# Four graph layers on one core: products in TensorE's idle stretches, row tiles shared by two engines, and an earlier start for two heads' scores

## The diff under test

It has three parts.

- `keep_warm(count, var)` issues `count` bf16 products of 128x512 into PSUM bank 0, which nobody reads, optionally after a wait for a given variance. It is called where TensorE has no work: after the first layer's loop, after its output product, ahead of each `turn_h`, and around the third layer's norms.
- Of the eight row tiles of `hn`, ScalarE writes tiles 2, 3 and 7, and VectorE the other five, as (x - mean) * rstd. Relu is taken later: by ScalarE in its copy of the transposes, and in the third layer's residual by VectorE as max(hn, 0) + bufc.
- `scores0(u)` waits for one clip of the last step ahead of heads 0 and 1, and for the second clip ahead of heads 2 and 3. Before, it waited for both ahead of all four.

```diff
--- before.py
+++ after.py
@@ -64,6 +64,7 @@
     return sum(masked_late(k) for k in range(n))
 
 
+SCALAR_NORMS = (2, 3, 7)
 SHIFT, GTOP, QTOP = 40.0, 75.0, 110.0
 FAR = QTOP + SHIFT
 MAKER1 = "VVGV" "VGVV" "GVVG" "VGVV" "GVGV" "VGVG" "VVGV" "VGVV"
@@ -229,7 +230,8 @@
         ln_var = signal("ln_var", 1 + 2 * 6)
         ln_rstd = signal("ln_rstd", 1 + 2 * 6)
         ln_coef = signal("ln_coef", 1 + 2 * 3)
-        h_tile = signal("h_tile", 4 * NT)
+        h_tile = signal("h_tile", NT + 3 * len(SCALAR_NORMS))
+        h_vec = signal("h_vec", 3 * (NT - len(SCALAR_NORMS)))
         turned = signal("turned", 2 * 6 + 2 * H1 // 2)
         actT = signal("actT", 2 * 6)
         qk_ps = signal("qk_ps", 4)
@@ -479,7 +481,8 @@
                         gp.wait_ge(lifted1.sem, lifted1.at(b, 2 * k + odd + 1))
                         cut1_ready.by(gp.tensor_tensor(tile, tile, mask_t[:, 2 * (n % 4) + odd, :], ALU.mult))
                 inv_root(3)
-                gp.wait_ge(h_tile.sem, h_tile.at(b, 3 * NT))
+                gp.wait_ge(h_tile.sem, h_tile.at(b, NT + 2 * len(SCALAR_NORMS)))
+                gp.wait_ge(h_vec.sem, h_vec.at(b, 2 * (NT - len(SCALAR_NORMS))))
                 add_row(xr, xr, BE2)
                 for u in range(2):
                     gp.wait_ge(resid_ready.sem, resid_ready.at(b, u + 1))
@@ -547,19 +550,24 @@
                                              ps[:, 2 * u:2 * u + 2, :], ACT.Identity, bias=bcol[:, u:u + 1]))
 
             def batch(b, last):
-                def norm_relu(c):
+                def norm(c):
 
                     for g in range(2):
                         act.wait_ge(ln_coef.sem, ln_coef.at(b, 2 * (c + 1) + g))
                         for t in range(g * HT, (g + 1) * HT):
-                            h_tile.by(act.activation(hn[:, t, :], xr[:, t, :], ACT.Relu, bias=shift[:, t:t + 1],
-                                                     scale=rstd[:, t:t + 1]))
+                            if t in SCALAR_NORMS:
+                                h_tile.by(act.activation(hn[:, t, :], xr[:, t, :], ACT.Identity,
+                                                         bias=shift[:, t:t + 1], scale=rstd[:, t:t + 1]))
 
                 def turn_out(dst, event, m):
 
                     for half in range(2):
                         act.wait_ge(turned.sem, turned.at(b, event + half + 1))
-                        actT.by(act.copy(dst[:, half * HALF:(half + 1) * HALF], ps[:, 6 + half, :]))
+                        src, cols = ps[:, 6 + half, :], slice(half * HALF, (half + 1) * HALF)
+                        if m % 2:
+                            actT.by(act.activation(dst[:, cols], src, ACT.Relu))
+                        else:
+                            actT.by(act.copy(dst[:, cols], src))
 
                 def high_parts():
                     for u in range(2):
@@ -580,7 +588,7 @@
                     if n >= H0 and n % H0 == 0:
                         sums_out(n // H0 - 1)
 
-                norm_relu(0)
+                norm(0)
                 turn_out(hT, 2, 1)
                 act.wait_ge(bias1_ready.sem, bias1_ready.at(b, 1))
                 act.wait_ge(rows_ps.sem, rows_ps.at(b, 2))
@@ -627,7 +635,7 @@
                 out1(H1 - 1)
                 turn_out(flat(bufd[:, :, :]), 4, 2)
 
-                norm_relu(1)
+                norm(1)
                 turn_out(hT, 6, 3)
                 high_parts()
                 for u in range(2):
@@ -660,7 +668,7 @@
                                             bias=bcol[:, 2:3]))
                 act.activation(act_tick[0:1, 1:2], neg_half[0:1, 0:1], ACT.Exp)
 
-                norm_relu(2)
+                norm(2)
                 turn_out(hT, 10 + H1, 5)
                 if not last:
                     early_norm(b, 1)
@@ -839,6 +847,10 @@
                         ve.wait_ge(ln_rstd.sem, ln_rstd.at(b, 2 * k + g))
                         ln_coef.by(ve.scalar_tensor_tensor(shift[:, tiles], mv[:, tiles, 0], -1.0,
                                                            rstd[:, tiles], ALU.mult, ALU.mult))
+                        for t in range(g * HT, (g + 1) * HT):
+                            if t not in SCALAR_NORMS:
+                                h_vec.by(ve.tensor_scalar(hn[:, t, :], src[:, t, :], mv[:, t, 0:1], rstd[:, t:t + 1],
+                                                          ALU.subtract, ALU.mult))
 
                 def ln_affine(src, k, ready, gamma, plus, dst, done, before=None):
 
@@ -1098,7 +1110,8 @@
                         half_of(rd, g).unsqueeze(3).broadcast_to([P, HT, H1, DH1]), ALU.mult))
                 for g in range(2):
                     after(marks[g])
-                    marks[g] = mark(ve.tensor_tensor(half_of(bufc, g), half_of(bufc, g), half_of(hn, g), ALU.add))
+                    marks[g] = mark(ve.scalar_tensor_tensor(half_of(bufc, g), half_of(hn, g), 0.0, half_of(bufc, g),
+                                                            ALU.max, ALU.add))
                 ln_affine(bufc, 4, lambda g: after(marks[g]), G1, lambda t: brow[:, BE1, :], bufc, x1_ready.by)
                 ve.wait_ge(plus_row.sem, plus_row.at(b, 4))
                 for g in range(2):
@@ -1208,8 +1221,23 @@
                         if t % 4 == 3:
                             turned.by(ins)
 
+                def keep_warm(count, var=None):
+
+                    if var is not None:
+                        pe.wait_ge(ln_var.sem, ln_var.at(b, var))
+                    for _ in range(count):
+                        pe.matmul(ps[:, 0, :], ident_b[:, :], block_t[:, 0, 0:HALF], start=True, stop=True)
+
                 def turn_h(m):
-                    turn(lambda t: hn[:, t, :], lambda t: pe.wait_ge(h_tile.sem, h_tile.at(b, m * NT + t + 1)))
+                    def normed(t):
+
+                        own = len([k for k in SCALAR_NORMS if k <= t])
+                        if t in SCALAR_NORMS:
+                            pe.wait_ge(h_tile.sem, h_tile.at(b, NT + (m - 1) * len(SCALAR_NORMS) + own))
+                        else:
+                            pe.wait_ge(h_vec.sem, h_vec.at(b, (m - 1) * (NT - len(SCALAR_NORMS)) + t + 1 - own))
+
+                    turn(lambda t: hn[:, t, :], normed)
 
                 def project(bank, lhsT, rhs=hT):
                     for half in range(2):
@@ -1247,9 +1275,9 @@
                 def scores0(u):
 
                     c, half = u // 2, u % 2
-                    if u:
-                        pe.wait_ge(clip_ready.sem, clip_ready.at(b, 2 * u))
                     for h in range(H0):
+                        if u and h % 2 == 0:
+                            pe.wait_ge(clip_ready.sem, clip_ready.at(b, 2 * u - 1 + h // 2))
                         rows = slice(h * DH0, (h + 1) * DH0)
                         ins = pe.matmul(ps[:, h, :], qk0[rows, 1, c * P:(c + 1) * P],
                                         qk0[rows, 0, half * HALF:(half + 1) * HALF], start=True, stop=True)
@@ -1287,11 +1315,15 @@
                     denominators0(u // 2, u % 2)
                     values0(u // 2, u % 2)
 
+                keep_warm(14)
                 pe.wait_ge(ctx0_done.sem, ctx0_done.at(b, 1))
                 rows_of(flat(bufc[:, :, :]), wT[:, 3, :], 4, D, 4,
                         lambda g: pe.wait_ge(ctx0_done.sem, ctx0_done.at(b, g + 1)), lin_ps)
 
 
+                keep_warm(8)
+                keep_warm(18, 2)
+                keep_warm(5, 4)
                 turn_h(1)
                 turned_out(1)(0)
                 turned_out(1)(1)
@@ -1396,6 +1428,8 @@
                         lin_ps.by(ins)
 
 
+                keep_warm(8)
+                keep_warm(5, 6)
                 turn_h(2)
                 pe.wait_ge(actT.sem, actT.at(b, 8))
                 qk_ps.by(project(0, wqkv[:, 0:D]))
@@ -1519,6 +1553,8 @@
                 values2(H1 * NT // 2 - 2)
                 values2(H1 * NT // 2 - 1)
                 turn_context(H1 // 2 - 1)
+                keep_warm(20)
+                keep_warm(12, 8)
                 turn(lambda t: bufc[:, t, :],
                      lambda t: t % HT or pe.wait_ge(x1_ready.sem, x1_ready.at(b, t // HT + 1)))
                 for half in range(2):
@@ -1529,6 +1565,9 @@
                         lambda g: pe.wait_ge(z_out.sem, z_out.at(b, g + 1)), lin_ps)
 
 
+                keep_warm(6)
+                keep_warm(22, 10)
+                keep_warm(5, 12)
                 turn_h(3)
                 lin_ps.by(rows_of(hT, w3cat[:, :], 0, D + 2, 3, turned_out(5)))
                 pe.wait_ge(lin_out.sem, lin_out.at(b, 2))
```

## The program it belongs to

```python
h = relu(layernorm(x)); x = x + L0(h, adj)   # 4 heads of 32, softmax in 8 chunks of 128 columns, Wo, residual, layernorm
h = relu(layernorm(x)); x = x + L1(h, adj)   # 8-head graph attention, e = leaky_relu(src_i + dst_j), W_out
h = relu(layernorm(x)); x = x + L2(h, adj)   # 8 heads of 16, masked softmax, residual, layernorm, FFN 128-128-128, layernorm
h = relu(layernorm(x)); x = x + L3(h, adj)   # 1-head graph attention, leaky_relu, softmax, elu
```

```python
scores = clip(q @ k.T / sqrt(32), -10, 10)
scores = where(mask == 0, -10, scores)
attn = softmax(scores, axis=-1)              # within each chunk of 128 columns
```

## The kernel as it stood

| what | before |
|---|---|
| median of 3 runs | 3160.14 us (3159.39 to 3162.66) |
| the profiled execution, its own time | 3154.98 us |
| its span | 3153.2 us |
| TensorE matmuls, busy share of the span | 77% |
| VectorE / ScalarE / GpSimd, busy share | 71% / 51% / 49% |
| TensorE's mean granted clock (1 is full speed) | 0.879 |
| ScalarE waiting for the shift ahead of the row tiles (`hn`, L555) | 306.2 us in 24 waits |
| third layer's bf16 products of 512 columns (L1447, L1450), distance of starts at granted clock 1.00 | 0.21 to 0.23 us |
| products with `wrow` (L1300) and with `wqkv` (L1216), mean of one instruction | 904 ns and 912 ns |

### Profiler output for the unedited kernel

The page is one execution under the profiler, slowest core; times in us unless marked ns, Lnnn a source line. Parts: engine busy times, 40 slices in busy tenths (PEclk is TensorE's granted clock), DMA queues, the critical chain, the costliest instruction groups (busy, mean ns, idle before and its releaser), DMA issues.

```text
span 3153.2 us, 46596 instructions
## 1 busy us (share of the span) xinstructions
PE 2417.7 (77%) x14429; PEld 1010.7 (32%) x14429; DVE 2238.6 (71%) x6516; ACT 1615.5 (51%) x1805; POOL 1553.9 (49%) x786
## 2 busy tenths in 40 slices
PE   2778966889668887688776897877968779677895
PEld 1233341333423224232242323423333233422334
DVE  4776758767577775778667686676867768577674
ACT  0573625746356453465445654454645646357361
POOL 1463715647246562465525565354743547356371
PEclk9887988879789898889988898988989889898897
DMA  2021000210002100011001010020100210002100
GB/s 81 1 54 36 7 1 11 51 41 1 8 8 48 41 1 8 14 42 41 1 8 41 18 37 1 8 54 17 25 1 8 54 25 18 1 7 47 34 8 7
DMA packets 55349, 72.16 MB, mean 23 GB/s; under 512 B 15472, under 2 KB 34544, under 8 KB 55088
## 3 DMA queue, kind: packets, MB, share of 16 engines
q1 hardware_dynamic: 52016, 65.78, 9.1%
q10 hardware_dynamic: 3072, 3.15, 0.5%
HBM read 10.03 MB, written 4.19 MB: 5 GB/s over the span
## 4 chain that ended last, share of the span: by engine, by line
issue 37%; POOL 30%; PE 20%; DVE 7%; ACT 4%; POOLq 0%; ACTq 0%; DVEq 0%; DMA 0%
POOL maps L497 15%; PE ps L1554 4%; POOL parts L480 4%; POOL maps L480 3%; PE ps L1207 3%; DVE maps L955 2%; PE ps L1254 2%; PE ps L1216 2%; POOL bufd L464 2%; POOL rstd L448 2%; POOL hn L480 2%; PE ps L1300 1%; PE ps L1268 1%; ACT maps L579 1%; PE ps L1226 1%
## 5 line engine op out<-in xcount | busy, mean ns | idle before, releaser
L497 POOL TENSOR_TENSOR maps<-maps,mask_t 128x1024 f32<-128x1024 f32 x304 | 643.3, 2134 | 234.9 <-ACT maps L653 234.5
L653 ACT ACTIVATE maps<-ps,bias 128x1024 f32<-128x1024 f32 x512 | 565.3, 1113 | 342.0 <-PE ps L1447 249.5
L1017 DVE SCALAR_TENSOR_TENSOR maps<-ps,ew,mask_t 128x1024 f32<-128x1024 f32 x336 | 405.6, 1272 | 34.0 <-PE ps L1317 33.9
L1038 DVE CUSTOM_DVE_ANT_0 junk<-ps,block_n,mhalf 128x512 bf16<-128x512 f32 x512 | 358.0, 747 | 59.5 <-issue 58.6
L1414 PE MATMUL ps<-arena 96*128 96x512 bf16 x896 | 353.3, 400 | 49.1 <-DMA arena<-parts 22.7
L1038 DVE CUSTOM_DVE_ANT_0 junk<-ps,block_n 128x512 bf16<-128x512 f32 x512 | 330.2, 686 | 49.3 <-issue 48.2
L955 DVE SCALAR_TENSOR_TENSOR maps<-ps,nlim_t 128x1024 f32<-128x1024 f32 x256 | 301.5, 1219 | 84.7 <-PE ps L1254 83.5
L1447 PE MATMUL ps<-arena 97*128 97x512 bf16 x1024 | 349.2, 387 | 0.0
L579 ACT ACTIVATE maps<-maps 128x1024 f32<-128x1024 f32 x256 | 269.9, 1057 | 149.2 <-DVE maps L955 144.5
L448 POOL TENSOR_TENSOR rstd<-mv,neg_half 128x4 f32<-128x4 f32 x96 | 95.6, 1010 | 432.7 <-DVE mv L830 432.7
L1467 PE MATMUL ps<-maps,v 128*32 128x512 f32 x2048 | 279.1, 603 | 0.0
(11 more groups left out here) (250 smaller groups left out, 4183.7 us busy)
## 6 DMA issues: line engine op xcount, KB each, us to landing
arena<-gsum SPq DMA_DIRECT2D x56, 512.0 KB, 5.5
arena<-parts SPq DMA_DIRECT2D x672, 32.0 KB, 2.0
maps<-in_adj SPq DMA_DIRECT2D x1, 4096.0 KB, 12.8
xin<-in_x SPq DMA_DIRECT2D x8, 512.0 KB, 3.8
out_x<-xr SPq DMA_DIRECT2D x8, 512.0 KB, 3.2
arena<-parts ACTq DMA_DIRECT2D x96, 32.0 KB, 2.0
wqkv<-in_L_gnn_w_qkv SPq DMA_DIRECT2D x1, 192.0 KB, 4.6
ffn<-in_L_gnn_w SPq DMA_DIRECT2D x2, 64.0 KB, 3.2
```

The source lines that it names most:

```text
L497: gated.by(gp.tensor_tensor(tile, tile, mask_t[:, n % NT, :], ALU.mult))
L653: p2_ready.by(act.activation(maps[:, n % 8, :].rearrange("p (a n) -> p a n", a=2), ps[:, 2 * (n % 2):2 * (n % 2) + 2, :], ACT.Sigmoid, bia ...
L1017: made1_ready.by(ve.scalar_tensor_tensor(made1[:, 2 * (k % RING1) + odd, :], ps[:, 2 * (h % 2):2 * (h % 2) + 2, :].rearrange("p a n -> p ( ...
L1038: nat_used.by(ve.tensor_tensor_reduce(junk[:, k % 3, :], ps[:, 6 + k % 2, :], block_n[:, it, half * HALF:(half + 1) * HALF], -1.0, half_mi ...
```

## Expected

Joints without overlap, with TensorE idle then at low clock, and VectorE in the first layer's score loop were taken to bound time; 8.4 + 5 + 3 = 16.4 us, less a sixth 13.7, times 8 is 110: 3050 us, between 3012 and 3098.

## On the chip

Change in run time: -1.5%.

The changed kernel takes 3105.77 us (median of 4 runs, 3100.8 to 3116.62) where the kernel before takes 3159.76 us beside it (3149.18 to 3162.66). The ratio is 0.9845, with a 95% interval of 0.9826 to 0.9864. That is a clear gain of 54 us, half of the 110 us forecast, and outside the range of 3012 to 3098.

A forecast was written before the change was run, and what follows sets the result against it.

The forecast's parts named there:

- a deduction of a sixth: Whole batch: taken off 16.4 us for gaps where the clock falls all the same and ScalarE's copies still queue, leaving 13.7.
- The clock: Products at the joints between layers: with the clock kept up they cost what their like costs elsewhere, 8.4 us a batch.
- The price of a held clock: Four products of 512 columns at a joint: 3.6 us a batch instead of 5.9 with the clock kept up.
- all on the path: Joint products: the whole 8.4 us a batch from the kept-up clock was claimed to lie on the path.
- The row tiles: Layer norms at joints: ScalarE keeps three of eight, last tile about 1.7 us sooner, three times a batch: 5 us.
- The scores: First layer's score loop: starting two heads after one clip hides scores under the other clip, 3 us a batch.
- The rival that the large groups of products without a reader would run at half clock: Four gaps: groups of 20 to 22 at 1.2 GHz delay transposes some 3 us each, about 3190 us; chance of slower 0.03.

## Review

### Why the prediction was right in direction and off by half

The joints between layers (norm, transposes, first product) did get shorter, by 9.7 us a batch, and the whole change gained 54 us. The main cause of what is missing against the forecast, 4.3 of 8.6 us a batch, is one wait in VectorE's stream. The last layer's first product (`w3cat`) got 1.5 us faster, but VectorE was still waiting for GpSimd ahead of the copies that fetch it. So the faster product gained nothing, and TensorE idled longer, lost its clock and handed 2.8 us a batch back behind it. With that one VectorE instruction moved behind the copies, the kernel took 3079.84 us instead of 3105.77 (21 us less by the ratios), the 2.8 us were gone, and 1.5 us more were gained ahead of the copies.

In sum, for batches 2 to 7: the forecast was 16.4 us gained and 2.7 taken off, so 13.7 a batch. The traces show 10.3 gained and 5.2 handed back, so 5.1. Of the 8.6 us missing, 6.1 are gains sized too large (clock 2.8, scores 2.3, row tiles 0.9) and 2.5 are losses that a deduction of a sixth did not cover.

- The clock, forecast at 8.4 us a batch: products at the joints ran at half clock and would take the time of their like at full clock. This gave 5.6 us. The output product gave 1.5 (forecast 1.4), the first FFN product with its transposes 0.8 (1.0), `wqkv` 1.8 up to its first copy (2.3; the whole product went from 6.0 to 3.7 us), `wrow` 1.5 (2.3), and `w3cat` nothing (1.4). The price of a held clock was right: the `wrow` product took 3.70 us instead of 5.7 to 6.0 in four of the six batches. In the other two the clock fell under it all the same (5.85 and 5.87 us).
- The step that failed for `w3cat` was "all on the path". The product did get 1.5 us shorter (3.50 to 2.02 us). But VectorE works in order, and between its tiles and the copies of this product stood a wait for GpSimd's root of the next graph. Before, this wait ended 1.90 us ahead of the copies, which waited for the product, and cost nothing. After, it ended 1.9 us behind the product. The Trainium skill (PSUM — Partial Sum Buffer, "Engine vs sequencer instructions") calls VectorE's queue strict FIFO. The trace agrees: the copy starts 0.1 us after the start of the shift that waited.
- The second step that failed was to price only the stretches that were slow before, and to take off just a sixth (2.7 us a batch) for the rest. The clock also fell in stretches that had been fast. In the last layer TensorE idled 3.57 us instead of 1.66, the granted clock after it was 0.57, and the row of scores, the product behind the copies, took 3.35 us instead of 1.98. Fourteen more products without a reader (bf16 products whose result nobody uses) in that wait held the clock at 1.00 and brought the kernel to 3093.22 us. In the second layer the same work took 16.7 us at a granted clock of 0.90 in one batch and 19.1 us at 0.73 in another batch of the same execution, which costs 1.1 us a batch on average.
- Of the 1.8 us gained at the `wqkv` product, 1.2 came back before the third layer's first sigmoid. There TensorE waits for copies into the stacks: it waited 29.2 us in all for them, in eight waits, against 22.7 before. That it is the transfers that absorb the gain is read from the traces alone; no run isolates it.
- The row tiles: 1.7 us sooner at three joints was forecast, 1.3 to 1.5 us measured, at the 0.28 us a tile that VectorE was forecast to take (three tiles in 0.85 us). The size was nearly right; that the parts can be added up was wrong. The row tiles alone made the kernel no faster (3151.72 us, ratio 0.9996), the products without a reader alone 0.2% (3143.43 us), both together 0.6% (3129.15 us). With ScalarE pacing the transposes over 3.2 us, the clock was 0.50 over them and over the product behind them at the first joint, in spite of the products issued just before. With the tiles divided the transposes took 1.9 us; the `wqkv` product behind them then ran at full clock in all eight batches and the `wrow` product in six, against four and none with the products without a reader alone. Without those products, the divided tiles shortened the joints too, but the last layer lost 2.7 us, at a granted clock of 0.50 where it had been 1.00, and behind the same wait of VectorE.
- The scores: 3 us a batch was forecast, 0.66 measured in that stage, 1.0 against the kernel with row tiles and products without a reader alone. The failed step was to read VectorE's idle time inside the loop as a gap that an earlier start of two heads would fill. From each batch's sixth clip on VectorE waited 3.3 us before and 3.5 after. Clips two steps apart start 7.34 us apart before (1281.61 and 1288.95) and 7.33 us after (1236.80 and 1244.13). The waits within such a stretch, before (first two lines) and after (last two):

```profile
1285.20 2.36 DVE L955 SCALAR_TENSOR_TENSOR maps<-ps,nlim_t 128x1024 f32<-128x1024 f32 x2 [0.22 <-PE ps L1254]
1288.95 2.36 DVE L955 SCALAR_TENSOR_TENSOR maps<-ps,nlim_t 128x1024 f32<-128x1024 f32 x2 [0.23 <-PE ps L1254]
...
1240.85 2.35 DVE L967 SCALAR_TENSOR_TENSOR maps<-ps,nlim_t 128x1024 f32<-128x1024 f32 x2 [0.59 <-PE ps L1282]
...
1244.13 2.29 DVE L967 SCALAR_TENSOR_TENSOR maps<-ps,nlim_t 128x1024 f32<-128x1024 f32 x2
```

Two waits of 0.22 and 0.23 us became one of 0.59. As the timeline reads, the scores of the next step stand in TensorE's stream behind sums and values that wait for ScalarE's exponential, so that the loop is paced by the ring clip, exponential, sums and values, scores; no run tests this. That the earlier start of two heads still came with a gain of 0.9% over the other two parts is mostly the second layer's clock, which fell late in two batches of six instead of all six. This is put down to a shift in time, not to a shorter wait, by argument alone.

- The rival that the large groups of products without a reader would run at half clock in front of the transposes, for 3190 us, did not come true. The groups of 20 took 4.48 us and those of 22 took 4.92 us in all eight batches, at full clock. A smaller group lost the clock: twelve products in the third layer's first norm took 2.76 us in three batches and 4.1 to 4.5 us in five, and in batches 2 to 7 the FFN stage was 0.8 us longer with the slow ones (16.84 against 16.07 us).

What stays open: which batch has the late fall in the second layer, and why row tiles and score order without the products took 3164 to 3166 us in five of six executions; the one in the trace took 3143 us. An estimate: six batches of 385.7 us, as the kernel before has two, instead of 382.3 us would add 20 us; no trace shows such an execution. It was not tried whether more products in front of the second layer's end would hold the clock there.

### What to carry to other kernels

Price a held clock over the whole period, not only at the places that are slow now: look at every later wait of TensorE, and ask how long it becomes when the product before it is twice as fast. When a product gets faster, check what stands ahead of its reader in that reader's own stream; moving one waiting instruction behind the copies was worth nearly half as much as the change itself. Products without a reader held the clock more often when the work right behind them was dense, so test such parts together; alone each may show nothing.

### What the runs showed of the hardware

- TensorE's granted clock was one of two levels, 1.2 or 2.4 GHz, in every stretch of the clock records of all eight traces. The same work in different batches of one execution got different shares of them (0.90 and 0.73 as means over the same stretch). The Trainium skill (TensorE: Matmul & The Clock Gate, "What's actually happening") says that the gate's observation runs free of the kernel, so that the place of a change depends on where work happens to fall. The traces are in line with it, though no run tests it: in the changed kernel batches 2 to 7 of one execution, which do the same work, took 376.2 to 379.5 us each.
- Shorter joints need not shorten a batch: with row tiles and score order alone, batches of 382.2 to 382.3 us had joints 4.4 us shorter in all than batches of 382.2 to 382.4 us of the kernel before, and, in part at half clock, a last layer 3.3 us longer and stack copies 0.8 us longer. Cut at the last layer's last division, the six batches from the second on took 382.28 to 382.30 us in that kernel; before, four took the same and the other two 385.71 and 385.72. What brings batches of two kernels to the same time is not shown.
- 14 bf16 products of 512 columns whose result nobody reads, issued where TensorE waited for VectorE's copies, took 3 us (2.97 us for 13 of them in the trace). They did not hold up the copies, but in four of eight batches the row of scores followed them without idle time; in the batch shown it began 0.3 us after the last copy had ended.
